# Attention masks written into the score banks by ScalarE and VectorE instead of added by a matmul

## The chip, the cores and the metric

One core of a Trainium2 chip runs the whole program. The metric is the time of one execution in microseconds, as the device measures it; the median of three runs is given. Engines: TensorE (PE), VectorE (DVE), ScalarE (ACT), GpSimd (POOL) and SyncE (SP), which issues most transfers.

## The reference, cut to what matters

There are 32 batches of 112 query rows and 375 keys, width 256, 16 heads of 16.

```
qh = heads(layernorm(x) @ wq + bq); kh = heads(ctx @ wk + bk); vh = heads(ctx @ wv + bv)
logits = qh . kh / sqrt(16) + mask * (-1e9)
x = x + softmax(logits) @ vh @ wo + bo
x = x + moe(layernorm(x))        # rms norm, top-1 of 8 experts, 256 -> 1024 -> 256
```

The mask is one 112 x 375 array for all batches and heads. The expert layer and its routing follow when all batches are through; the change does not touch them.

## The kernel before, in words

The attention part is a software pipeline. A step works on several batches at once: batch(-2) is normalised, batch(-1) gets its keys and queries, batch(0) gets values, scores and row maxima, batch(1) gets transposed scores, exponentials and the product with the values, batch(2) its output projection, batch(3) its centring. `Step.batch(lag)` is the step's number less the lag. Each engine has its own list in program order (`step`, on TensorE `step_front` and `step_back`), and waits on semaphores. Four steps are peeled, then a loop of two steps a round runs to batch 27, and the last are peeled again.

The heads go in four quads of four. For each quad TensorE computes four scores with the query rows as output rows (`scores`, L1230, four banks `shared_bank`), VectorE takes each row's masked maximum (`row_maxima`, L1725, four instructions a quad). `bank_free(st, quad, r)` makes TensorE wait for maximum r of a quad before it writes that bank again: `project_keys` (L1307), `project_values` (L1321), `project_queries` (L1342) use the same banks. Maxima carry a minus sign.

The softmax needs the scores a second time, transposed (keys as output rows), with the row maximum subtracted and the mask added. The keys are three chunks of up to 128 (c = 0, 1, 2), each with a bank `scoreT_bank[c]`. Keys and queries are split in a high and a low 16-bit part; `GROUPS` lists the four pairs of parts, which SP stacks on 4 x 32 partitions (`k_stack`, `q_stack`, from `k_spill` and `q_spill` in DRAM), so that one matmul of 128 contraction rows gives all four products. For a quad and a chunk `scores_transposed` does one matmul for maxima and mask (L1256, 448 columns) and two for the products (L1250, 224 columns). The maxima get there so: when all 16 of a batch are done, TensorE transposes them with rows of the identity beside them (`transpose_maxima`, L1241), VectorE multiplies them by a pattern into `max_rows` (`spread_maxima`, L1736), and the stationary `mask_keys` holds ones and the scaled mask.

ScalarE takes the exponentials from the banks (`exponentials`, L959, three a quad), besides copies and the high parts (`keys_high` L976, `queries_high` L984). TensorE multiplies them by the values (`values`, L1291). In the middle of the step VectorE turns the queries' projection into gate logits and residual: `queries_low` (L1676), `gate_of_x`, `add_residual` (L1761 to L1770, of which L1766 raises gate_added and L1770 ends the statistics). `scores(3)` waits for gate_added. L922 is ScalarE's first copy of the identity into a bank, L1629 a VectorE copy of the opening, L807 GpSimd's fill of pattern rows.

## Time and profile before

| what | us |
|---|---|
| median of 3 runs (819.22 to 823.25) | 821.84 |
| the profiled execution | 820.71 |
| its span, first to last instruction | 819.0 |
| TensorE busy in the span | 757.8 |
| VectorE, ScalarE, GpSimd busy | 584.0, 436.3, 562.6 |

The span is shorter than the execution's time, as start and end lie around it. Busy times are sums over a program with stages of different kinds: the attention loop runs until about 579 us, then comes the routing, then the expert layer from about 640 us.

### The profile page before, as it was taken

To read this page: it belongs to the slowest core of one execution; us is meant where nothing else is said; L and a number is where in the kernel's file an instruction comes from. 1 tells how busy PE (TensorE), PEld (TensorE's weight loads), DVE (VectorE), ACT (ScalarE), POOL (GpSimd) and SP (SyncE) were. 2 spreads that over 40 slices of the span, in tenths; PEclk is the share of its full clock that TensorE was granted. 3 is DMA by queue.
4 is the path that set the end of the run, shared out by engine and by line. 5 is a ranking of instruction groups with operands and counts; after the bars stand their busy time and mean duration, and the time that the engine had idled before them with its cause. 6 is when DMAs were issued, how large, how long until landed. Compare 5 with 4: busy or idle time off the path is not lost.

```text
span 819.0 us, 27441 instructions
## 1 busy us (share of the span) xinstructions
PE 757.8 (93%) x8200; PEld 520.2 (64%) x8201; DVE 584.0 (71%) x1858; ACT 436.3 (53%) x1032; POOL 562.6 (69%) x788
## 2 busy tenths in 40 slices
PE   4699999999999999999999999998419999999995
PEld 3466666666666666666666666665218777777773
DVE  4767777777778777777777777775466777777654
ACT  3266666666666666666666666655304333333341
POOL 4677676777667776677677777665527777777661
PEclk9799999999999999999999999999759999999999
DMA  6677666777667776678776788654152222323330
GB/s 174 182 189 196 193 168 182 196 199 207 165 179 191 196 211 196 187 202 211 217 209 180 204 209 224 186 159 110 53 226 71 83 82 84 87 82 85 77 74 12
DMA packets 107885, 129.78 MB, mean 158 GB/s; under 512 B 14045, under 2 KB 98039, under 8 KB 107320
## 3 DMA queue, kind: packets, MB, share of 16 engines
q1 hardware_dynamic: 100840, 115.98, 52.4%
q0 software_dynamic: 6160, 12.88, 5.5%
q8 instruction: 27, 0.44, 0.2%
q10 hardware_dynamic: 832, 0.27, 0.2%
q14 instruction: 26, 0.21, 0.1%
HBM read 93.94 MB, written 36.06 MB: 159 GB/s over the span
## 4 chain that ended last, share of the span: by engine, by line
PE 88%; DVE 4%; issue 3%; POOL 2%; DMA 1%; ACT 1%; DVEq 0%; ACTq 0%; POOLq 0%
PE ps L1518 12%; PE ps L1291 10%; PE ps L1256 9%; PE ps L1307 9%; PE ps L1250 8%; PE ps L1321 8%; PE ps L1541 7%; PE ps L1230 5%; PE ps L1342 4%; PE ps L1544 4%; PE ps L1370 4%; PE ps L1356 2%; PE ps L1345 1%; PE ps L1503 1%; PE ps L1241 1%
## 5 line engine op out<-in xcount | busy, mean ns | idle before, releaser
L959 ACT ACTIVATE arena_b<-ps 128x448 f32<-128x448 f32 (+1 forms) x384 | 194.0, 540 | 115.3 <-PE ps L1250 87.6
L1725 DVE CUSTOM_DVE_ANT_0 arena_w<-ps,arena_w 112x375 bf16<-112x375 f32 x256 | 140.1, 547 | 74.3 <-PE ps L1230 67.5
L1725 DVE CUSTOM_DVE_ANT_0 arena_b<-ps,arena_w 112x375 bf16<-112x375 f32 x256 | 139.5, 545 | 0.0
L1256 PE MATMUL ps<-arena_b,arena_w 128*128 128x448 bf16 x384 | 131.8, 358 | 0.4 <-DVE arena_b L1736 0.4
L1250 PE MATMUL ps<-arena_b 128*128 128x224 f16 x768 | 131.9, 260 | 0.0
L1117 ACT ACTIVATE arena_b<-ps,b_sb 128x256 f32<-128x256 f32 (+1 forms) x168 | 63.1, 437 | 122.5 <-PE ps L1518 122.5
L1518 PE MATMUL ps<-arena_b,w_parts 128*128 128x256 f16 (+1 forms) x1008 | 103.5, 256 | 1.6 <-DVE arena_b L1936 1.6
L716 POOL TENSOR_TENSOR arena_w<-arena_w 128x448 f16<-128x448 f16 x64 | 65.7, 1048 | 51.8 <-ACT arena_w L984 51.7
L1250 PEld LDWEIGHTS ps<-arena_b 128*128 128x128 f16 x768 | 72.8, 98 | 41.8 <-issue 6.0
L1291 PE MATMUL ps<-arena_b 128*17 128x112 f32 (+1 forms) x3072 | 99.1, 261 | 0.0
L1518 PEld LDWEIGHTS ps<-arena_b,w_parts 128*128 x1008 | 87.0, 97 | 15.2 <-issue 2.0
L1541 PE MATMUL ps<-arena_w,arena_b 128*128 x280 | 92.1, 379 | 0.0
L722 POOL TENSOR_TENSOR arena_b<-arena_b 128x512 f16<-128x512 f32 x64 | 55.8, 872 | 50.0 <-ACT arena_b L968 50.0
L1291 PEld LDWEIGHTS ps<-arena_b 128*17 128x17 f32 (+1 forms) x3072 | 66.0, 97 | 22.9 <-issue 17.8
L1321 PE MATMUL ps<-arena_w,arena_b 128*128 128x256 f16 x576 | 79.6, 274 | 0.8 <-DVE arena_b L1725 0.8
L1307 PE MATMUL ps<-arena_b,arena_w 128*128 128x375 f16 x384 | 75.0, 333 | 3.9 <-DVE arena_b L1725 3.9
L1544 PE MATMUL ps<-arena_w,arena_b 128*128 x280 | 76.3, 273 | 0.0
L1321 PEld LDWEIGHTS ps<-arena_w,arena_b 128*128 128x128 f16 x576 | 53.9, 98 | 12.8 <-DVE arena_b L1725 7.4
L1307 PEld LDWEIGHTS ps<-arena_b,arena_w 128*128 128x128 f16 x384 | 33.3, 100 | 40.3 <-issue 15.6
L875 POOL DMA_INDIRECT arena_b<-centred_rows,arena_b x35 | 36.0, 1028 | 31.6 <-DVE arena_b L1911 16.7
L976 ACT ACTIVATE arena_b<-ps,arena_w 128x375 f16<-128x375 f32 x64 | 36.8, 576 | 38.1 <-PE ps L1307 38.1
L895 POOL DMA_INDIRECT out<-arena_b x35 | 38.2, 1092 | 24.0 <-DVE arena_b L1972 14.6
(209 smaller groups left out, 1389.2 us busy)
## 6 DMA issues: line engine op xcount, KB each, us to landing
arena_b<-k_spill SPq DMA_DIRECT2D x128, 192.0 KB, 3.8
arena_b<-in_L_ffn_W SPq DMA_DIRECT2D x64, 256.0 KB, 4.3
arena_b<-q_spill SPq DMA_DIRECT2D x128, 112.0 KB, 4.3
k_spill<-arena_b SPq DMA_DIRECT2D x32, 384.0 KB, 2.6
arena_b<-in_ctx SPq DMA_DIRECT2D x32, 375.0 KB, 4.6
arena_w<-in_x SPq DMA_DIRECT2D x64, 112.0 KB, 4.4
q_spill<-arena_w SPq DMA_DIRECT2D x32, 224.0 KB, 2.1
w_spill<-arena_b SPq DMA_DIRECT2D x16, 256.0 KB, 2.7
```

The lines of the kernel that those rows point to most:

```text
L716: pool.tensor_tensor(q_parts[par][:, part], q_split[:, part].unsqueeze(2).to_broadcast([P, DT, 2, T]), rows, ALU.mult).then_inc(q_parts_re ...
L959: nc.scalar.activation(probsT[u % PROB_BUFFERS][0:n], scoreT_bank[c][0:n, 0:QUAD * T], ACT.Exp, scale=1.0 / SCALE_SCORES).then_inc(probs_r ...
L1117: last = nc.scalar.activation(h_act[g % H_BANKS][:, i * n:(i + 1) * n], ps[:, 1 + g % H_BANKS, i * n:(i + 1) * n], ACT.Silu, bias=b1_sb[:, ...
L1250: mm = pe.matmul(scoreT_bank[c][:, 2 * i * T:2 * (i + 1) * T], k_stack[par][:, r, j, c * P:(c + 1) * P], q_stack[par][:, r, j].rearrange(" ...
L1256: return pe.matmul(scoreT_bank[c][:, 0:QUAD * T], mask_keys[:, quad, c, :], max_rows[par].rearrange("p h t -> p (h t)"), start=start, stop ...
L1291: mm = pe.matmul(out_bank[32 * r:32 * r + VW, quad * T:(quad + 1) * T], v_aug[par][0:n, c, QUAD * quad + r, :], probsT[u % PROB_BUFFERS][0 ...
L1307: mm = pe.matmul(bank[:, 0:S], wk_parts[:, w_part, k, j * P:(j + 1) * P], ctx_parts[par][:, c_part, k, 0:S], start=k == 0 and n == 0, stop ...
L1321: mm = pe.matmul(bank[:, (c % 2) * D:(c % 2 + 1) * D], ctx_parts[par][:, c_part, k, c * P:(c + 1) * P], wv_parts[:, w_part, k, :], start=k ...
L1518: mm = pe.matmul(ps[:, 1 + g % H_BANKS, c * n:(c + 1) * n], w1_parts[:, w_part, bass.ds(e, 1), k, f * P:(f + 1) * P].rearrange("p o f -> p ...
L1541: pe.matmul(ps[:, 5 + t % 2, :].rearrange("p (s d) -> p s d", s=2), hidden_high, w2_parts[:, bass.ds(e, 1), f // 2, :, f % 2, :].rearrange ...
L1544: mm = pe.matmul(ps[:, 5 + t % 2, D:2 * D], hidden_low, w2_parts[:, bass.ds(e, 1), f // 2, 0, f % 2, :].rearrange("p o d -> p (o d)"), sta ...
L1725: nc.vector.tensor_tensor_reduce(out=masked_scores[r % 2], in0=shared_bank[r][0:T, 0:S], in1=mask_bias, scale=-1.0, scalar=3.4e38, op0=ALU ...
```

## The change

GROUPS loses the pair low x low. In its place the fourth block of the stacks has one row (row 96): 32768 in the key stack, the scaled maxima in the query stack, so that the products subtract the maxima. The transpose of the maxima is split in halves of eight heads (8 x 112); ScalarE copies each half to SBUF and SP moves it into row 96. The mask is no longer a matmul for chunks 0 and 1: after a quad's exponential of chunk 0 ScalarE copies the mask of 448 columns into that bank for the next quad, after that of chunk 1 VectorE does so, and the products add to what stands there. Chunk 2 keeps a matmul. In the opening the mask rows are no longer loaded and scaled four times; the mask is transposed by TensorE instead, and GpSimd fills row 96 of both key stacks.

```diff
-GROUPS = ((0, 0), (0, 1), (1, 0), (1, 1))
+GROUPS = ((0, 0), (0, 1), (1, 0))
+MAX_ROW = 32 * len(GROUPS)
+MAX_SCALE = 32768.0
+SEEDED = 2
...
+            def move_maxima(st, lag, j):
+                b, par = st.batch(lag), st.parity(lag)
+                wait_apart(sp, max_copied[j], b + 1, sp_passed)
+                sp.dma_start(q_stack[par][MAX_ROW:MAX_ROW + 1, :, j].rearrange("o r a t -> o (r a) t"),
+                             max_rows[j]).then_inc(max_moved[j], 16)
...
+                if st.exists(1):
+                    move_maxima(st, 1, 1)
                 if st.exists(-1) and st.exists(-3):
...
+                if st.exists(0):
+                    move_maxima(st, 0, 0)
                 if st.exists(-1):
...
-                for g in range(QUADS):
-                    first = slice(32 * g, 32 * g + QUAD)
-                    pool.memset(mask_keys[first, g].rearrange("p c k -> p (c k)"), 1.0).then_inc(patterns_ready, 1)
-                pool.wait_ge(patterns_ready, 3 * QUADS)
+                for par, words in enumerate(k_stack_words):
+                    pool.wait_ge(patterns_ready, par + 1)
+                    pool.memset(words[MAX_ROW:MAX_ROW + 1].bitcast(F16), MAX_SCALE).then_inc(patterns_ready, 1)
+                pool.wait_ge(patterns_ready, N_PATTERNS)
...
+            def seed_masks(st, quad):
+                if quad < QUADS - 1 or st.exists(0):
+                    b = st.batch(1)
+                    if not st.in_loop and b == 0 and quad == 0:
+                        act.wait_ge(b1_copied, 2)
+                    act.wait_ge(probs_ready, UNITS * b + CHUNKS * quad + 1)
+                    nc.scalar.activation(scoreT_bank[0][:, 0:QUAD * T].rearrange("p (h t) -> p h t", h=QUAD),
+                                         mask_seeds[:, 0].unsqueeze(1).to_broadcast([P, QUAD, T]), ACT.Copy
+                                         ).then_inc(mask_seeded[0], 1)
+
+            def copy_maxima(st, lag, j):
+                act.wait_ge(maxT_ready[j], st.batch(lag) + 1)
+                nc.scalar.activation(max_rows[j], max_bank[j], ACT.Copy, scale=1.0 / MAX_SCALE).then_inc(max_copied[j], 1)
...
-                    exponentials(st, 0, (0, 1))
+                    exponentials(st, 0, (0,))
+                    copy_maxima(st, 1, 1)
+                    exponentials(st, 0, (1,))
                 if st.exists(-1):
                     keys_high(st.batch(-1), st.parity(-1), 0)
                 if st.exists(1):
                     exponentials(st, 0, (2,))
+                    seed_masks(st, 0)
...
-                    exponentials(st, 1, (0, 1, 2))
+                    exponentials(st, 1, (0,))
+                    seed_masks(st, 1)
+                    exponentials(st, 1, (1, 2))
...
-                    exponentials(st, 2, (0, 1, 2))
+                    exponentials(st, 2, (0,))
+                    seed_masks(st, 2)
+                    exponentials(st, 2, (1, 2))
+                if st.exists(-1):
+                    act.wait_ge(queries_ready, st.batch(-1) + 1)
+                if st.exists(0):
+                    copy_maxima(st, 0, 0)
                 if st.exists(-1):
                     queries_high(st.batch(-1))
...
-                    exponentials(st, 3, (0, 1, 2))
+                    exponentials(st, 3, (0,))
+                    seed_masks(st, 3)
+                    exponentials(st, 3, (1, 2))
...
+                    pe.wait_ge(max_copied[0], b + 1)
                     if st.exists(2):
                         pe.wait_ge(x1_ready, st.batch(2) + 1)
                         pe.wait_ge(gate_added, st.batch(2) + 1)
...
-            def transpose_maxima(st):
-                pe.wait_ge(max_ready, H * (st.batch(0) + 1))
...
-                pe.transpose(max_bank[:, 0:T], maxima, ident[0:T, 0:T]).then_inc(maxT_ready, 1)
+            def transpose_maxima(st, lag, j):
+                b = st.batch(lag)
+                if j == 0:
+                    bank_free(st, 2, 0)
+                else:
+                    pe.wait_ge(max_ready, H * (b + 1))
...
+                    wait_count(pe, probs_ready, UNITS * b)
+                pe.transpose(max_bank[j], maxima[:, HPT * j:HPT * (j + 1)], ident[0:T, 0:T]).then_inc(maxT_ready[j], 1)
...
-                    for c in chunks:
-                        wait_count(pe, probs_ready, UNITS * b + c - (CHUNKS - 1))
-                        products(c, True)
-                    pe.wait_ge(max_rows_ready, b + 1)
-                    for c in chunks:
-                        maxima_and_mask(c, False).then_inc(scoresT_ready, 1)
-                else:
-                    for c in chunks:
+                if quad % 2 == 0 and 0 in chunks:
+                    pe.wait_ge(max_moved[quad // 2], 16 * (b + 1))
+                for c in chunks:
+                    in_place = c < SEEDED and (st.in_loop or b > 0 or quad > 0)
+                    if in_place:
+                        pe.wait_ge(mask_seeded[c], QUADS * b + quad)
+                    else:
+                        if c == CHUNKS - 1 and quad == 0:
+                            pe.wait_ge(max_copied[1], b + 1)
                         wait_count(pe, probs_ready, UNITS * b + CHUNKS * quad + c - (CHUNKS - 1))
-                        maxima_and_mask(c, True)
-                        products(c, False).then_inc(scoresT_ready, 1)
+                        pe.matmul(scoreT_bank[c][:, 0:QUAD * T], mask_parts[:, c * P:(c + 1) * P],
+                                  spread_ident.rearrange("p h t -> p (h t)"), start=True, stop=False,
+                                  skip_group_check=True)
+                    for i in range(2):
+                        r = (2 * quad + i) % PAIRS
+                        mm = pe.matmul(scoreT_bank[c][:, 2 * i * T:2 * (i + 1) * T].rearrange("p (a t) -> p a t", a=2),
+                                       k_stack[par][0:MAX_ROW + 1, r, quad // 2, c * P:(c + 1) * P],
+                                       q_stack[par][0:MAX_ROW + 1, r, quad // 2],
+                                       start=False, stop=i == 1, skip_group_check=True)
+                    mm.then_inc(scoresT_ready, 1)
...
                     scores_transposed(st, 0, (0, 1))
+                    transpose_maxima(st, 1, 1)
...
                     scores_transposed(st, 2, (1, 2))
+                if st.exists(0):
+                    transpose_maxima(st, 0, 0)
                 if st.exists(-1):
                     project_queries(st)
...
                     values(st, 1, 3)
-                if st.exists(0):
-                    transpose_maxima(st)
...
+            def seed_masks(st, quad):
+                if quad < QUADS - 1 or st.exists(0):
+                    b = st.batch(1)
...
+                    wait_apart(dve, probs_ready, UNITS * b + CHUNKS * quad + 2, dve_passed)
+                    nc.vector.tensor_copy(scoreT_bank[1][:, 0:QUAD * T].rearrange("p (h t) -> p h t", h=QUAD),
+                                          mask_seeds[:, 1].unsqueeze(1).to_broadcast([P, QUAD, T])
+                                          ).then_inc(mask_seeded[1], 1)
...
                 if st.exists(2):
                     divide_heads(st)
+                if st.exists(1):
+                    seed_masks(st, 0)
                 if st.exists(0):
                     row_maxima(st, 1)
...
                     keys_low(st.batch(-1), st.parity(-1), 1)
+                if st.exists(1):
+                    seed_masks(st, 1)
                 if st.exists(0):
                     row_maxima(st, 2)
...
                     add_residual(st)
+                if st.exists(1):
+                    seed_masks(st, 2)
                 if st.exists(0):
                     row_maxima(st, 3)
-                if st.exists(0):
-                    spread_maxima(st)
+                if st.exists(1):
+                    seed_masks(st, 3)
```

## Rows read from the trace of the kernel before

**Rows 1.** Windows: stretch, length, busy of PE, PEld, DVE, ACT, POOL; clock, DMA share, GB/s.

```profile
300.00:400.00 100.00, 99.27 (x1204) 66.15 (x1202) 75.78 (x274) 65.71 (x154) 71.61 (x106) 1.00 0.75 204
```

**Rows 2.** Timeline of TensorE, one step: start us, duration us, line, shapes.

```profile
314.16 0.37 PE L1230 MATMUL ps<-arena_b,arena_w 32*112 32x375 f16 x4
...
315.46 1.13 PE L1307 MATMUL ps<-arena_b,arena_w 128*128 128x375 f16 x6
...
317.89 0.35 PE L1256 MATMUL ps<-arena_b,arena_w 128*128 128x448 bf16 x1
318.08 0.35 PE L1250 MATMUL ps<-arena_b 128*128 128x224 f16 x2
318.37 0.77 PE L1291 MATMUL ps<-arena_b 128*17 128x112 f32 x24
319.07 0.37 PE L1230 MATMUL ps<-arena_b,arena_w 32*112 32x375 f16 x4
...
320.27 1.13 PE L1307 MATMUL ps<-arena_b,arena_w 128*128 128x375 f16 x6
...
323.28 0.37 PE L1230 MATMUL ps<-arena_b,arena_w 32*112 32x375 f16 x4
...
324.47 1.15 PE L1342 MATMUL ps<-arena_w 128*128 128x112 f32 x8
...
327.98 0.37 PE L1230 MATMUL ps<-arena_b,arena_w 32*112 32x375 f16 x4
...
329.17 0.83 PE L1321 MATMUL ps<-arena_w,arena_b 128*128 128x256 f16 x6
...
330.82 0.31 PE L1241 MATMUL ps<-ident,arena_b 112*128 112x112 f32 x1
331.08 0.37 PE L1230 MATMUL ps<-arena_b,arena_w 32*112 32x375 f16 x4
```

**Rows 3.** Timeline of TensorE: first score group of the first and of batch 31's step.

```profile
57.12 0.37 PE L1230 MATMUL ps<-arena_b,arena_w 32*112 32x375 f16 x4
...
553.18 0.37 PE L1230 MATMUL ps<-arena_b,arena_w 32*112 32x375 f16 x4
```

**Rows 4.** Timeline of VectorE, same step, and idle before with its releaser.

```profile
326.59 0.57 DVE L1676 SCALAR_TENSOR_TENSOR arena_w<-ps,arena_w 128x112 f16<-128x112 f32 x2 [0.77 <-ACT arena_w L984]
...
327.55 0.15 DVE L1766 TENSOR_TENSOR gate_logits<-ps,gate_logits 112x8 f32 x1
...
328.25 0.18 DVE L1770 BATCH_NORM_AGGREGATE arena_b<-arena_b 112x2 f32<-112x6 f32 x1 [0.15 <-DVE arena_b L1768]
328.55 0.55 DVE L1725 CUSTOM_DVE_ANT_0 arena_w<-ps,arena_w 112x375 bf16<-112x375 f32 x1
...
331.25 0.62 DVE L1736 TENSOR_TENSOR arena_b<-ps,arena_w 128x448 bf16<-128x448 f32 x1 [0.74 <-PE ps L1241]
```

**Rows 5.** Timeline of ScalarE, same step.

```profile
316.78 0.58 ACT L976 ACTIVATE arena_b<-ps,arena_w 128x375 f16<-128x375 f32 x1 [0.48 <-PE ps L1307]
317.25 0.54 ACT L959 ACTIVATE arena_b<-ps 119x448 f32<-119x448 f32 x1
...
325.96 0.60 ACT L984 ACTIVATE arena_w<-ps,arena_w 128x112 f16<-128x112 f32 x2 [0.80 <-PE ps L1345]
```

**Rows 6.** Timeline of the opening, three engines: copies and fills.

```profile
4.25 0.60 ACT L922 ACTIVATE ps<-ident 128x512 f32<-128x512 f32 x1
...
15.43 0.24 DVE L1629 COPY arena_w<-arena_w 128x224 f32<-128x224 f32 x1
...
25.59 1.80 POOL L807 MEMSET arena_w<- 4x384 bf16 x4 [1.08 <-DVE arena_w L1657]
```

**Rows 7.** SP's issues, and DMA issues of 331 to 348: KB, us to landing.

```profile
315.53 1.77 SPq L572 DMA_DIRECT2D arena_b<-q_spill  x4
...
arena_b<-q_spill SPq DMA_DIRECT2D x4, 112.0 KB, 4.3
```

More of the change, by code:

```diff
@@ L300, in build @@
         v_aug = [carve("b", P, CHUNKS, H, VW) for _ in range(2)]
-        mask_rows = q_stack_words[1][:, 2 * P:2 * P + KEYS]
         probsT = [carve("b" if i < 2 else "a", P, QUAD * T) for i in range(PROB_BUFFERS)]
         masked_scores = [carve("ab"[i], T, (S + 1) // 2).bitcast(BF16)[:, 0:S] for i in range(2)]
-        maxima = carve("a", T, P)
-        max_rows = [carve("a", P, QUAD * T // 2).bitcast(BF16).rearrange("p (h t) -> p h t", h=QUAD) for _ in range(2)]
+        maxima = carve("a", T, H)
+        max_rows = [carve("a", HPT, T // 2).bitcast(F16) for _ in range(DT)]
         oT = carve("b", P, 4, T)
@@ L426, in build @@
         x_tail_loaded = sem("x_tail_loaded")
-        mask_cleared = sem("mask_cleared")
-        mask_loaded = sem("mask_loaded")
+        mask_seeded = [sem(f"mask_seeded{c}") for c in range(SEEDED)]
         ln1_stats = sem("ln1_stats")
@@ L455, in build @@
         max_ready = sem("max_ready")
-        maxT_ready = sem("maxT_ready")
-        max_rows_ready = sem("max_rows_ready")
+        maxT_ready = [sem(f"maxT_ready{j}") for j in range(DT)]
+        max_copied = [sem(f"max_copied{j}") for j in range(DT)]
+        max_moved = [sem(f"max_moved{j}") for j in range(DT)]
         scoresT_ready = sem("scoresT_ready")
@@ L830, in step, with spread_identity @@
                     context_low(st.batch(-2), st.parity(-2), 1)
-            def fixed_columns():
-                for g in range(QUADS):
-                    first = slice(32 * g, 32 * g + QUAD)
-                    pool.tensor_copy(head_rows[first], ident[first, 32 * g:32 * g + QUAD]).then_inc(patterns_ready, 1)
-                    pool.wait_ge(patterns_ready, 2 * g + 1)
-                    pool.tensor_copy(maxima[:, 32 * g + QUAD:32 * (g + 1)], ident[0:T, QROWS * g:QROWS * (g + 1)]
-                                     ).then_inc(patterns_ready, 1)
-                    pool.wait_ge(patterns_ready, 2 * g + 2)
+            def spread_identity():
+                pool.tensor_copy(spread_ident, ident[0:T, 0:T].unsqueeze(1).to_broadcast([T, QUAD, T])
+                                 ).then_inc(patterns_ready, 1)
             opening = Step(-1)
-            fixed_columns()
             for i in range(len(CTX_SPANS)):
@@ L1175, in transpose_b1, with transpose_masks @@
                              ).then_inc(b1T_ready, 1)
+            def transpose_masks():
+                pe.wait_ge(mask_ready, R_MASK_BIAS)
+                for c in range(SEEDED):
+                    mm = pe.transpose(seed_bank[:, c * T:(c + 1) * T], mask_bias[:, c * P:(c + 1) * P], ident[0:T, 0:T])
+                mm.then_inc(b1T_ready, 1)
             def out_bias():
@@ L1652, in keep_pairs, with mask_stationary @@
                                             ).then_inc(pair_keep_ready, 1)
-            def scale_masks():
-                dve.wait_ge(mask_loaded, 16 * QUADS)
-                for g in range(QUADS):
-                    nc.vector.tensor_scalar(mask_keys[:, g].rearrange("p c k -> p (c k)"), mask_rows, NEG_BIG, SCALE_SCORES,
-                                            ALU.mult, ALU.mult).then_inc(mask_ready, 1)
+            def mask_stationary():
+                dve.wait_ge(mask_ready, R_MASK_BIAS)
+                nc.vector.tensor_copy(mask_parts[:, 0:S], mask_bias).then_inc(mask_ready, 1)
+            def seed_masks(st, quad):
+                if quad < QUADS - 1 or st.exists(0):
+                    b = st.batch(1)
+                    if not st.in_loop and b == 0 and quad == 0:
+                        dve.wait_ge(b1_copied, 2)
+                    wait_apart(dve, probs_ready, UNITS * b + CHUNKS * quad + 2, dve_passed)
+                    nc.vector.tensor_copy(scoreT_bank[1][:, 0:QUAD * T].rearrange("p (h t) -> p h t", h=QUAD),
+                                          mask_seeds[:, 1].unsqueeze(1).to_broadcast([P, QUAD, T])
+                                          ).then_inc(mask_seeded[1], 1)
             def add_out_bias():
@@ L1712, in row_maxima @@
                 b = st.batch(0)
-                if quad == 0:
-                    wait_count(dve, maxT_ready, b)
                 j, a = quad // 2, quad % 2
+                if a == 0:
+                    wait_count(dve, maxT_ready[j], b)
                 for r in range(QUAD):
-                    head = HPT * j + 2 * r + a
-                    column = 32 * (head // QUAD) + head % QUAD
+                    column = HPT * j + 2 * r + a
                     if r == 0:
@@ L1728, in row_maxima @@
                         accum_out=maxima[:, column:column + 1]).then_inc(max_ready, 1)
-            def spread_maxima(st):
-                b, par = st.batch(0), st.parity(0)
-                if not st.in_loop and b == 0:
-                    dve.wait_ge(patterns_ready, 2 * QUADS)
-                wait_count(dve, scoresT_ready, UNITS * (b - 1) if st.in_loop or b > 1 else 0)
-                dve.wait_ge(maxT_ready, b + 1)
-                nc.vector.tensor_tensor(max_rows[par], max_bank[:, 0:T].unsqueeze(1).to_broadcast([P, QUAD, T]),
-                                        head_rows.unsqueeze(2).to_broadcast([P, QUAD, T]), ALU.mult
-                                        ).then_inc(max_rows_ready, 1)
             def centre(st):
```

98 lines of the change are left out of this document (45 added, 53 removed).

## The prediction

> **What bounds the kernel now.** I read the windows first, then one step of the loop engine by engine in the timeline, then the queue of transfers. In the middle of the loop TensorE is busy 99.27 of 100 us at the full granted clock, while VectorE has 75.78, ScalarE 65.71 and GpSimd 71.61 [rows 1]. Read so, TensorE is the bound and every matmul taken away is time won. But a busy TensorE in this profile also covers the modelled tails of pipelined matmuls, so the step has to be read from starts. I call the starts of the four score groups L1230 of a step s0 to s3. In the step from 314.16 [rows 2] the starts are s0 314.16, project_keys(0) 315.46, s1 319.07, project_keys(1) 320.27, s2 323.28, project_queries 324.47, s3 327.98, project_values(2) 329.17, next s0 331.08. That cuts 16.92 us into 1.30, 3.61, 1.20, 3.01, 1.19, 3.51, 1.19 and 1.91. From the first s0 of a full step (57.12) to that of batch 31 (553.18) lie 29 steps in 496.06 us, 17.11 each [rows 3].
>
> The three 1.19 to 1.20 are the point. After each score group stands a matmul that reuses the first score bank and so waits for the first row maximum of that quad. VectorE starts that maximum 0.57 us after the group (327.98 to 328.55), it takes 0.55, and TensorE goes on 0.07 after its end, at 329.17 [rows 2, 4]. The transposed scores of chunks 1 and 2 stand inside this stretch; making them shorter does not move its end. So the 0.19 us of a mask matmul (317.89 to 318.08 [rows 2]) can be won only where no such wait follows.
>
> The Trainium skill (Perfetto Trace Analysis, Identifying the Most-Contended Engine) says that matmul busy share is no measure of TensorE's headroom, and that weight-load busy share is a better one. The trace agrees: weight loads are busy 66.15 of the same 100 us [rows 1]. By the busy share the change would end near 780 us (below), by the page's measure TensorE has room and the waits decide.
>
> **The change, section by section of a step.** Removed on TensorE: 8 of 12 mask matmuls, 8 x 0.19 = 1.52 us. The dropped fourth group changes no column count, so no matmul gets shorter; two of eight stack transfers go.
>
> *Prices.* The trace has no copy of 448 words from SBUF into a bank by VectorE. Below lies the SBUF-to-SBUF copy of 224 in 0.24 [rows 6], so some 0.40 for 448; above the 448-column product from a bank, 0.62 [rows 4]. A bank is on one side here too, so I take 0.54, nearer the second. For ScalarE's copy the bounds are 0.41, an estimate from 375 columns in 0.58 and 448 in 0.54 [rows 5] with a quarter taken off, and 0.60 for 512 columns into a bank [rows 6]; I take 0.54. For the copy of 8 x 112 maxima: nothing to 0.30, half of the pair of 128 x 112 in 0.60 [rows 5]; I take 0.20. For one small transpose: nothing to the 0.26 from L1241 to the next group [rows 2]; I take 0.25.
> The Trainium skill (VectorE: DVE Perf Modes, Why PSUM operands drop a tier) says that a copy with one side in PSUM loses the double rate of SBUF copies, which fits the upper price. The trace shows the double rate only between SBUF tiles; of a copy into a bank it shows nothing. By the double rate the sum below would be 0.14 a step less.
>
> 1. s0 to project_keys(0): spread_maxima no longer stands ahead of row_maxima(0), so this becomes the same wait as elsewhere, 0.57 + 0.62 = 1.19. Behind it fit the scores, four products and the new transpose of the second half of the maxima. Now 1.30 here, more in other steps.
> 2. project_keys(0) to s1: the chunk 0 mask goes, but scores_transposed(1, chunk 0) now waits for ScalarE's seed, which stands behind keys_high and the third exponential. keys_high starts 1.32 after project_keys (315.46 to 316.78), the exponential 0.47 later and takes 0.54 [rows 5]; starts overlap by about 0.1; then 0.54 of seed and 0.07 to TensorE: 2.84. Products and values follow, 0.29 + 0.70 [rows 2]: 3.82. TensorE alone would need 3.61 - 0.19 = 3.42. Cost 0.21 instead of a gain. Queued behind the waiting products are the values and s1.
> 3. s1 to project_keys(1): 1.19. VectorE's seed of chunk 1 fills an idle stretch ahead of row_maxima(1) and costs nothing; without that cover, 0.54.
> 4. project_keys(1) to s2: 3.01 - 0.19 = 2.82. Here the seed is ready, as ScalarE wrote it right after the exponential of quad 1, and this is the one clean gain.
> 5. s2 to project_queries: 1.19 plus the transpose of the first half, which waits for the same maximum: 1.44.
> 6. project_queries to s3: s3 waits for gate_added. ScalarE gets to queries_high 1.49 later (324.47 to 325.96), now behind copy_maxima, + 0.20; VectorE starts 0.63 later (326.59) and ends L1766 at 327.70, + 1.11; + 0.07 [rows 2, 4, 5]. Sum 3.50, where TensorE without the mask would take 3.32. No gain.
> 7. s3 to project_values(2): VectorE now puts its seed between the statistics L1770 and row_maxima(3). L1766 ends at 327.70 and L1770 at 328.43, 0.73 later; + 0.54 seed + 0.62 to the first maximum = 1.89 after gate_added, 1.82 after s3 instead of 1.19. Cost 0.63. TensorE's own products of chunk 1 wait for the same seed.
> 8. project_values(2) to the next s0: 1.91 less the transpose that left, 0.26: 1.65.
>
> Sum: 1.19 + 3.82 + 1.19 + 2.82 + 1.44 + 3.50 + 1.82 + 1.65 = 17.43 us, against 17.11: + 0.32. Over 29 steps 9.3 us.
>
> Outside these steps: the mask's four row transfers and four copies go from the opening, two transposes and small copies come, and GpSimd fills row 96 of both stacks. Four fills of 384 columns take 1.80 [rows 6]; by columns (3072 each) the two would take up to 7 us. They run in the first step and their first reader is a step later, so I count nothing; uncovered they would cost up to 7 less the 1.80 that goes, 5 us. The first half's row is moved by SP ahead of q_spill, some 5 us before its reader. The second half stands behind six stack transfers, where eight now take 0.44 us each to issue (four in 1.77), with 4.3 us median to landing [rows 7]: about 7 us after s0, its reader at s0 + 8.0. Nothing, but with little room.
>
> The profiled execution took 820.71 us (span 819.0), the median of the runs 821.84. 820.7 + 9.3 = **830 us**.
>
> Bounds of the unknown costs per step: with all prices at their low end 17.43 - 0.14 - 0.13 - 0.25 - 0.20 = 16.71, 809 us; at the high end (+ 0.08 + 0.06 + 0.01 + 0.10, and 0.13 if TensorE goes on 0.2 instead of 0.07 after ScalarE's seed) 17.81, 841 us.
>
> **The rivals.**
> (a) *The seeds are ready in time, the 1.19 us waits stay.* Sections 2, 6 and 7 then fall to 3.42, 3.32 and 1.19: 16.22 a step, 0.89 less, 29 x 0.89 = 26: about 795 us. For it: ScalarE and VectorE have 24 to 34% idle. Against: idle time elsewhere does not help, the seed of quad 2 stands behind gate_added in program order. It decides if VectorE reaches that seed 0.6 us earlier than I read.
> (b) *TensorE is the bound after all.* All 1.52 us less a 0.25 us transpose on 32 batches: 41 us, 780. For it the busy share; against it the three equal 1.19.
> (c) *Only one of the two stalls appears, or the prices lie at their low end.* Without section 7's 0.63 the step is 16.80, 812 us; cheap prices give 809; small overlaps more bring it to 821. This is also the case in which the change does almost nothing.
> (d) *The moved row comes late.* If the second half lands 0.5 us or more after s0 + 8.0, each step adds that: 845 us and more.
>
> **How the numbers follow.** Forecast 0.55, (a) 0.12, (b) 0.04, (c) 0.22, (d) 0.07. The likeliest gives 830 (its own range 823 to 841). The range 805 to 843 leaves out (a), (b) and part of (d), 0.2 together. About 0.5% (4 us) is what a measurement can tell from no change: below 817.7 lie (a), (b) and a third of (c), 0.24; within it the rest of (c) and the low edge of the forecast, 0.21; above 0.55.
>
> **What would show it.** After the change: 8 L1256-like matmuls fewer a batch; the distance from s1, s2 to the next reuse of the bank still about 1.2; s3 to project_values(2) about 1.8, with VectorE's seed just ahead of row_maxima(3); TensorE idle ahead of the quad 1 products, released by ScalarE's seed; steps of 17.3 to 17.5. Steps near 16.2 would make (a) right, TensorE waits on a transfer (d). It would be wrong above all if VectorE's seed did not hold up row_maxima(3).

## The result and the profile after

| | before | after |
|---|---|---|
| median, us | 822.27 (819.22 to 823.25, 5 runs) | 837.93 (836.85 to 842.79, 5 runs) |
| ratio | | 1.0209 (95%: 1.0188 to 1.0229) |
| profiled execution and its span | 820.71, 819.0 | 842.79, 840.9 |
| mean step, first s0 to batch 31's s0, 29 steps | 17.11 | 17.68 |

The change makes the kernel 2.1% slower, 15.7 us by the medians. The direction, the place and the largest stall were forecast; the size was not: 830 us meant +1.0%, and the measured loss is twice that.

First the windows of the same stretch, for [rows 1] (stretch, length, busy of PE, PEld, DVE, ACT, POOL, clock, DMA share, GB/s).

```profile
300.00:400.00 100.00, 88.63 (x1117) 59.99 (x1116) 83.73 (x281) 75.32 (x182) 69.14 (x99) 1.00 0.60 174
```

TensorE went from 99.27 to 88.63 us of 100 and does fewer instructions, at the same clock of 1.00. The work has left TensorE; VectorE has 8 us and ScalarE 10 us more. The step grew all the same.

TensorE's timeline of one step (score groups are L1282 now, products L1327, for [rows 2]).

```profile
203.45 0.37 PE L1282 MATMUL ps<-arena_b,arena_w 32*112 32x375 f16 x4
...
204.81 1.12 PE L1359 MATMUL ps<-arena_b,arena_w 128*128 128x375 f16 x6 [0.40 <-DVE arena_w L1785]
...
207.63 0.36 PE L1327 MATMUL ps<-arena_b 97*128 97x224 f16 x2 [0.21 <-ACT ps L983]
...
208.63 0.37 PE L1282 MATMUL ps<-arena_b,arena_w 32*112 32x375 f16 x4
...
209.82 1.13 PE L1359 MATMUL ps<-arena_b,arena_w 128*128 128x375 f16 x6
...
212.98 0.37 PE L1282 MATMUL ps<-arena_b,arena_w 32*112 32x375 f16 x4 [0.26 <-issue]
...
214.17 0.26 PE L1297 MATMUL ps<-ident,arena_w 112*8 112x112 f32 x1
214.27 1.12 PE L1394 MATMUL ps<-arena_w 128*128 128x112 f32 x8
...
217.85 0.37 PE L1282 MATMUL ps<-arena_b,arena_w 32*112 32x375 f16 x4 [0.28 <-DVE gate_logits L1816]
219.05 0.36 PE L1327 MATMUL ps<-arena_b 97*128 97x224 f16 x2 [0.82 <-DVE ps L1717]
...
219.64 0.82 PE L1373 MATMUL ps<-arena_w,arena_b 128*128 128x256 f16 x6
...
221.36 0.37 PE L1282 MATMUL ps<-arena_b,arena_w 32*112 32x375 f16 x4
```

The first and the last start of the 29 steps in the same timeline, for [rows 3]: 512.66 us, 17.68 a step.

```profile
61.94 0.37 PE L1282 MATMUL ps<-arena_b,arena_w 32*112 32x375 f16 x4
...
574.60 0.37 PE L1282 MATMUL ps<-arena_b,arena_w 32*112 32x375 f16 x4
```

In the step the brackets now name the stalls: ScalarE's seed (0.21), VectorE's seed (0.82), gate_added (0.28), and an idle 0.26 before s2 for which no releaser is named. The eight sections, as the prediction cuts a step, are these (us; means of 27 steps after 80 us, worked out from the starts):

| section | before | forecast | after |
|---|---|---|---|
| 1 s0 to project_keys(0) | 1.43 | 1.19 | 1.30 |
| 2 to s1 | 3.61 | 3.82 | 3.80 |
| 3 to project_keys(1) | 1.20 | 1.19 | 1.19 |
| 4 to s2 | 3.02 | 2.82 | **3.05** |
| 5 to project_queries | 1.19 | 1.44 | 1.28 |
| 6 to s3 | 3.52 | 3.50 | 3.60 |
| 7 to project_values(2) | 1.19 | 1.82 | 1.76 |
| 8 to the next s0 | 1.96 | 1.65 | 1.72 |
| sum | 17.11 | 17.43 | 17.71 |

VectorE around s2 and s3 of the same step (for [rows 4]), and GpSimd's instruction beside the centre.

```profile
211.09 1.19 DVE L1793 TENSOR_SCALAR arena_w<-arena_w,arena_b 112x256 f32<-112x256 f32 x1
212.19 0.60 DVE L1729 SCALAR_TENSOR_TENSOR arena_b<-ps,arena_w,arena_b 128x375 f16<-128x375 f32 x1
...
217.44 0.16 DVE L1816 TENSOR_TENSOR gate_logits<-ps,gate_logits 112x8 f32 x1
...
218.36 0.63 DVE L1717 COPY ps<-arena_w 128x448 f32<-128x448 f32 x1
218.90 0.54 DVE L1785 CUSTOM_DVE_ANT_0 arena_w<-ps,arena_w 112x375 bf16<-112x375 f32 x1
```

```profile
211.03 1.09 POOL L717 TENSOR_TENSOR arena_w<-arena_b,arena_w 128x512 f32 x1 [0.18 <-POOL arena_w L715]
```

The page's groups of the two seeds (busy us, mean ns of one, idle before):

```profile
L1717 DVE COPY ps<-arena_w 128x448 f32<-128x448 f32 x127 | 78.8, 621 | 2.2 <-ACT arena_b L969 1.3
...
L983 ACT ACTIVATE ps<-arena_w 128x448 f32<-128x448 f32 x127 | 70.0, 551 | 3.0
```

Two things are to be seen. The seed at 218.36 stands ahead of the first maximum at 218.90, as forecast: section 7. And keys_low(1), L1729, for which s2 waits, starts only as centre, L1793, ends; that one instruction takes 1.19 us, and it began 0.06 us behind an instruction of GpSimd. s2 (212.98) starts 0.19 us after keys_low(1) ends (212.79), and it does so in all 24 steps of the loop. In the loop of the kernel before that distance is 0.19 to 0.52, and TensorE is never idle ahead of s2. These are its centre and its keys_low(1) in the step of [rows 2]:

```profile
321.53 0.94 DVE L1743 TENSOR_SCALAR arena_w<-arena_w,arena_b 112x256 f32<-112x256 f32 x1
322.40 0.60 DVE L1668 SCALAR_TENSOR_TENSOR arena_b<-ps,arena_w,arena_b 128x375 f16<-128x375 f32 x1
```

keys_low(1) ends at 323.00 there, and s2 starts at 323.28: against 0.19 the cover is 0.1 us.

ScalarE in the same step (for [rows 5]): keys_high, third exponential, seed of quad 0; later the copy of maxima and queries_high.

```profile
206.13 0.58 ACT L1006 ACTIVATE arena_b<-ps,arena_w 128x375 f16<-128x375 f32 x1 [0.87 <-PE ps L1359]
206.60 0.54 ACT L969 ACTIVATE arena_b<-ps 119x448 f32<-119x448 f32 x1
207.03 0.55 ACT L983 ACTIVATE ps<-arena_w 128x448 f32<-128x448 f32 x1
...
215.73 0.25 ACT L990 ACTIVATE arena_w<-ps 8x112 f16<-8x112 f32 x1 [0.96 <-PE ps L1397]
215.89 0.56 ACT L1014 ACTIVATE arena_w<-ps,arena_w 128x112 f16<-128x112 f32 x2
```

ScalarE is idle for 0.87 us ahead of keys_high and does the seed behind it: the order costs TensorE its 0.21 us.

### The profile page after: what moved, and what is told of

It reads as the page before. It is cut to its first block, busy times and chain, and to the rows that moved or that the text cites. A ratio compares the mean times of both kernels' runs of the same rounds, so it can differ in the third digit from the quotient of the medians.

```text
span 840.9 us, 27693 instructions
## 1 busy us (share of the span) xinstructions
PE 723.9 (86%) x7980; PEld 502.7 (60%) x7981; DVE 639.5 (76%) x1948; ACT 505.4 (60%) x1224; POOL 568.6 (68%) x779
## 4 chain that ended last, share of the span: by engine, by line
PE 66%; DVE 13%; issue 11%; ACT 6%; DMA 1%; ACTq 1%; DVEq 1%; POOL 0%; POOLq 0%
PE ps L1572 11%; PE ps L1359 9%; PE ps L1343 8%; PE ps L1595 7%; PE ps L1327 6%; PE ps L1373 5%; PE ps L1282 4%; PE ps L1598 4%; PE ps L1394 4%; DVE arena_w L1785 3%; DVE ps L1717 3%; ACT arena_b L969 2%; ACT ps L983 2%; ACT arena_w L1014 2%; PE ps L1322 2%
## 5 line engine op out<-in xcount | busy, mean ns | idle before, releaser
L969 ACT ACTIVATE arena_b<-ps 128x448 f32<-128x448 f32 (+1 forms) x384 | 196.3, 537 | 61.6 <-PE ps L1327 58.9
L1327 PE MATMUL ps<-arena_b 97*128 97x224 f16 x768 | 133.9, 262 | 32.2 <-DVE ps L1717 24.7
L1327 PEld LDWEIGHTS ps<-arena_b 97*128 97x128 f16 x768 | 62.4, 98 | 87.6 <-DVE ps L1717 41.0
L732 POOL TENSOR_TENSOR arena_b<-arena_b 128x512 f16<-128x512 f32 x64 | 55.8, 872 | 70.3 <-ACT arena_b L998 69.6
L1717 DVE COPY ps<-arena_w 128x448 f32<-128x448 f32 x127 | 78.8, 621 | 2.2 <-ACT arena_b L969 1.3
L983 ACT ACTIVATE ps<-arena_w 128x448 f32<-128x448 f32 x127 | 70.0, 551 | 3.0
L1282 PE MATMUL ps<-arena_b,arena_w 32*112 32x375 f16 x512 | 48.2, 365 | 19.7 <-DVE gate_logits L1816 8.8
L1373 PEld LDWEIGHTS ps<-arena_w,arena_b 128*128 128x128 f16 x576 | 56.5, 99 | 7.5 <-DVE arena_w L1785 1.4
```

The source lines that it names most:

```text
L969: nc.scalar.activation(probsT[u % PROB_BUFFERS][0:n], scoreT_bank[c][0:n, 0:QUAD * T], ACT.Exp, scale=1.0 / SCALE_SCORES).then_inc(probs_r ...
L983: nc.scalar.activation(scoreT_bank[0][:, 0:QUAD * T].rearrange("p (h t) -> p h t", h=QUAD), mask_seeds[:, 0].unsqueeze(1).to_broadcast([P, ...
L1282: mm = pe.matmul(shared_bank[r][0:T, 0:S], q_parts[par][rows, 0, j, a, :], k_parts[par][rows, 0, j, 0:S], start=True, stop=True)
L1327: mm = pe.matmul(scoreT_bank[c][:, 2 * i * T:2 * (i + 1) * T].rearrange("p (a t) -> p a t", a=2), k_stack[par][0:MAX_ROW + 1, r, quad // 2 ...
L1373: mm = pe.matmul(bank[:, (c % 2) * D:(c % 2 + 1) * D], ctx_parts[par][:, c_part, k, c * P:(c + 1) * P], wv_parts[:, w_part, k, :], start=k ...
L1717: nc.vector.tensor_copy(scoreT_bank[1][:, 0:QUAD * T].rearrange("p (h t) -> p h t", h=QUAD), mask_seeds[:, 1].unsqueeze(1).to_broadcast([P ...
```

## The experiments

Times are medians; ratios are to the kernel before on the same chip. Its medians there are 820.5, 820.8 and 820.8 us, so the kernel after, at 1.0209, stands at about 838.

**One move at a time, from the kernel after.** VectorE's seed of quad 2:

```diff
                     row_maxima(st, 2)
+                if st.exists(1):
+                    seed_masks(st, 2)
                 if st.exists(-1):
                     queries_low(st.batch(-1))
...
                     add_residual(st)
-                if st.exists(1):
-                    seed_masks(st, 2)
```

> The kernel after, with one change: VectorE's seed of quad 2 stands between row_maxima(2) and queries_low, where VectorE is idle for 0.97 us a step in the kernel after, and no longer between the statistics and row_maxima(3). Theory (the steps are set by the waits for the first maximum, and this seed of 0.62 us holds up the fourth): s3 to project_values(2) falls from 1.76 to about 1.2 and the exponentials of quad 3 come earlier, so that s0 to project_keys(0) falls from 1.30 to about 1.2; 0.65 a step, 29 steps, 19 us: about 819 us, the time before. Rival 1 (VectorE's load is what costs, wherever the seed stands): project_queries to s3 grows by what s3 to project_values(2) loses, 838 us. Rival 2 (TensorE's own work sets the step): 838 us too, with s3 to project_values(2) shorter and the next sections longer.

820.55 us, ratio 1.0003 (0.9984 to 1.0023), as the theory had it. Section 7 is 1.19, section 6 stays 3.60, the step is 17.15. Section 1 stayed at 1.30, so that part of the expectation missed. VectorE's load is unchanged; the 17 us lay in the place of one instruction. VectorE's rows now show the seed in the old gap, and the maximum right after the statistics; TensorE goes on 1.18 after s3:

```profile
378.44 0.62 DVE L1717 COPY ps<-arena_w 128x448 f32<-128x448 f32 x1
379.49 0.58 DVE L1737 SCALAR_TENSOR_TENSOR arena_w<-ps,arena_w 128x112 f16<-128x112 f32 x2 [0.43 <-ACT arena_w L1014]
...
381.43 0.55 DVE L1785 CUSTOM_DVE_ANT_0 arena_w<-ps,arena_w 112x375 bf16<-112x375 f32 x1
```

```profile
380.86 0.37 PE L1282 MATMUL ps<-arena_b,arena_w 32*112 32x375 f16 x4 [0.29 <-DVE gate_logits L1816]
...
382.04 0.83 PE L1373 MATMUL ps<-arena_w,arena_b 128*128 128x256 f16 x6
```

ScalarE's seed of quad 0:

```diff
                     exponentials(st, 0, (1,))
+                    seed_masks(st, 0)
                 if st.exists(-1):
                     keys_high(st.batch(-1), st.parity(-1), 0)
                 if st.exists(1):
                     exponentials(st, 0, (2,))
-                    seed_masks(st, 0)
```

> The kernel after, with one change: ScalarE's seed of quad 0 stands ahead of keys_high(0), where ScalarE is idle for 0.8 us a step, instead of behind the third exponential. Theory: the 0.21 us for which TensorE waits on that seed goes, and project_keys(0) to s1 falls from 3.80 to 3.42 to 3.6 (3.42 is TensorE's own work; the lower end is not reached if keys_low(0) or the heads' division is late for s1): 0.2 to 0.38 a step, 29 steps, 6 to 11 us, 827 to 832 us. Rival (that section is set by keys_high and keys_low of the next keys, not by the seed): no change, 838 us.

823.95 us, ratio 1.0032 (1.0008 to 1.0056). The theory holds for section 2 (3.44), and there is more: section 4 fell too, from 3.05 to 2.87 (some 5 us of the 14 gained), though nothing there was moved. The reason is in VectorE's and GpSimd's rows of this run:

```profile
378.26 0.41 DVE L1793 TENSOR_SCALAR arena_w<-arena_w,arena_b 112x256 f32<-112x256 f32 x1
```

```profile
378.39 1.23 POOL L717 TENSOR_TENSOR arena_b<-arena_b 128x512 f16<-128x512 f32 x1
```

The centre now starts 0.13 us ahead of GpSimd's instruction instead of 0.06 behind it. It takes 0.41 us instead of 1.19, and GpSimd's takes 1.23 instead of 1.09. So the order decides which of the two is stretched, though a bare lead in the rows is not enough. In two steps of the same run the centre starts 0.10 and 0.09 us ahead and still takes 1.33 and 1.32; with leads of 0.11 us and more it takes 0.41. One of the two:

```profile
309.22 1.33 DVE L1793 TENSOR_SCALAR arena_w<-arena_w,arena_b 112x256 f32<-112x256 f32 x1
```

```profile
309.32 1.09 POOL L717 TENSOR_TENSOR arena_b<-arena_b 128x512 f16<-128x512 f32 x1
```

The centre behind keys_low(1):

```diff
+                if st.exists(1):
+                    seed_masks(st, 1)
+                if st.exists(-1):
+                    keys_low(st.batch(-1), st.parity(-1), 1)
                 if st.exists(3) and (st.in_loop or st.base != B + 2):
                     centre(st)
-                if st.exists(-1):
-                    keys_low(st.batch(-1), st.parity(-1), 1)
-                if st.exists(1):
-                    seed_masks(st, 1)
```

> The kernel after, with one change: in VectorE's third stretch the order is seed(1), keys_low(1), centre instead of centre, keys_low(1), seed(1). Theory for the section that was forecast at 2.82 and came out at 3.05 (s2 waits for keys_low(1), which stands behind a centre of 1.09 us mean): project_keys(1) to s2 falls to 2.82 to 2.85; the centre then ends about when s2's first bank is full, so s2 to project_queries grows by 0 to 0.15. Net 0.1 to 0.23 a step, 29 steps, 3 to 7 us: 831 to 835 us. Rival (keys_high on ScalarE, or values and products on TensorE, set s2): project_keys(1) to s2 stays at 3.05, 838 us or later.

833.65 us, ratio 1.0154 (1.0130 to 1.0178). Section 4 is 2.83, the forecast 2.82, and section 5 stays at 1.29. The step is 17.49, and 29 x 0.22 is 6.4 us. The median shows 4 us, as it lies between 831.4 and 831.5 in two executions and 835.8 and 835.9 in two; the profiled one, 835.94, opened late, at 44.06 (see the end). This undoes the term that failed.

The fills of row 96:

```diff
-                if not st.in_loop and st.base == 0:
-                    fixed_rows()
...
+                if not st.in_loop and st.base == 0:
+                    fixed_rows(0)
                 if st.exists(-1):
                     mask_queries(st)
+                if not st.in_loop and st.base == 0:
+                    fixed_rows(1)
```

> The kernel after, with one change: GpSimd's two fills of row 96, 2.68 us each, stand before and after mask_queries of the first step, where GpSimd is idle for 3.13 and 2.71 us, instead of between split_w1 and queries_rstd. Theory (the fills hold up queries_rstd, x, and with it TensorE in the first step): the first s0 of a full step comes at 40 to 41 us instead of 43.85, the rest is unchanged: 834 to 835 us. Rival (the opening is longer by the new transposes, copies and transfers, or by the lower granted clock there): 43.5 or later, 838 us.

839.14 us, ratio 1.0222 (1.0205 to 1.0238), so the theory falls: the median gained nothing. The first s0 came at 39.09. With the fills where the change put them it came at 39.29 in the run with VectorE's seed moved and at 43.68 in the one with ScalarE's. The 4.3 us by which the profiled execution after opened later differ between executions, and in those that open at 39 us the fills cost nothing, as forecast. The late openings are taken up at the end.

**What masks cost TensorE, from the kernel before.** The matmul for maxima and mask of one chunk is left out for quads 1 to 3, in one run for the second chunk and in one for the first. Mask and maxima are then not applied there. The edit for the second chunk:

```diff
-                        maxima_and_mask(c, True)
-                        products(c, False).then_inc(scoresT_ready, 1)
+                        if c != 1:
+                            maxima_and_mask(c, True)
+                        products(c, False, c == 1).then_inc(scoresT_ready, 1)
```

> The kernel before, with the mask matmuls of the second chunk left out for quads 1 to 3 (their mask and maxima are not applied in that chunk): three matmuls of 0.19 us a step, all between a score group and the matmul that waits for the first row maximum. Theory: those waits absorb them, the 1.19 us stay: 0 a step, 822 us (820 to 823). Rival (a TensorE busy 99% is the bound): 3 x 0.19 x 29 = 16 us less, 806 us.

820.85 us, ratio 1.0000 (0.9991 to 1.0009). Three of twelve mask matmuls a step are worth nothing; every section is as before. The 1.19 us waits absorb them.

> The kernel before, with the mask matmuls of the first chunk left out for quads 1 to 3 (their mask and maxima are not applied in that chunk): three matmuls of 0.19 us a step, each in the stretch between project_keys(0), project_keys(1) or project_queries and the next score group, where no maximum is waited for. Theory: quad 1's comes off in full (0.19), quad 2's in part, as s2 waits for keys_low(1) behind the centre (3.02 to about 2.88), quad 3's almost in full, 0.19 (gate_added is ready 0.02 later): 0.5 a step, 29 steps, 15 us: 807 us (804 to 811). Rival 1 (VectorE's and ScalarE's chains set all of these stretches): 820 or more. Rival 2 (TensorE alone is the bound): 806, as for the second chunk; the two kernels together tell.

816.55 us, ratio 0.9943 (0.9928 to 0.9957): 4 us instead of 15. Section 2 fell by 0.19 in full; section 4 did not fall (3.07), its centre takes 1.09 us; section 6 did not fall at all (3.52). Rows of that run, VectorE and TensorE around s3:

```profile
376.12 0.16 DVE L1767 TENSOR_TENSOR gate_logits<-ps,gate_logits 112x8 f32 x1
```

```profile
376.56 0.37 PE L1230 MATMUL ps<-arena_b,arena_w 32*112 32x375 f16 x4 [0.20 <-issue]
```

gate_added ends at 376.28 and s3 starts 0.28 us later with TensorE idle. So s3 hung on VectorE's chain before the change already.

The same with keys_low(1) ahead of the centre:

> The kernel before with the first chunk's mask matmuls of quads 1 to 3 left out (as in the earlier run: their mask and maxima are not applied there) and, in addition, keys_low(1) ahead of the centre on VectorE. Theory (without the second edit the section to s2 did not fall, 3.02 to 3.07, as keys_low(1) behind a centre of 1.09 us took TensorE's place; s3 follows gate_added by 0.28 us and not by 0.07, so it cannot fall at all): project_keys(1) to s2 is 2.82, project_queries to s3 stays at 3.49 to 3.52: 0.24 x 29 = 7 us less than that run, about 809.5 us. Rival (a slower step elsewhere takes it back): 814 to 817.

809.07 us, ratio 0.9860 (0.9844 to 0.9876), as the theory had it. Section 4 is 2.83, section 6 is 3.52.

**No seed at all, from the kernel after.** The two seed_masks do nothing, the products start their banks, and the mask is not applied in chunks 0 and 1.

> The kernel after, without any seed: the products of chunks 0 and 1 start their banks themselves, and the mask is not applied in these two chunks. Theory: what the seeds cost is all in the stalls they put ahead of the products and of row_maxima(3). Without them project_keys(0) to s1 is 3.42, s3 to project_values(2) 1.2, s0 to project_keys(0) 1.2, project_queries to s3 3.4 to 3.5 (gate_added), and project_keys(1) to s2 stays at 3.0 because keys_low(1) behind the centre does not hang on seeds: 3.42 + 1.2 x 4 + 0.1 + 3.0 + 3.5 + 1.7 = 16.5 a step, 1.2 less than after, 29 x 1.2 = 35 us: about 803 us. Rival (the new transposes, copies and row transfers cost as much as the seeds): 815 to 838 us. If project_keys(1) to s2 falls to 2.82 here, the centre is not what holds s2.

803.95 us, ratio 0.9801 (0.9781 to 0.9822), a step of 16.55: all the loss is in what hangs on the seeds. But section 4 is 2.83 and not 3.0, and the inference that I had tied to this was wrong: the centre has a mean of 0.43 us in this run, as GpSimd's work lies elsewhere against it. Its length is not a property of the centre.

**GpSimd alone, from the kernel after:**

```diff
-                if st.exists(0):
-                    split_w2(st)
                 if st.exists(1):
                     residual(st)
                 if st.exists(-2):
                     context_low(st.batch(-2), st.parity(-2), 0)
+                if st.exists(0):
+                    split_w2(st)
```

> The kernel after with one change on GpSimd alone: split_w2 (three instructions of 1.04 to 1.09 us) stands behind residual and the first context_low instead of ahead of them, so that GpSimd is not splitting while VectorE centres. No other engine's program changes. Theory (the centre takes 0.41 us by itself, as in the run without seeds and the one with the early seed of quad 0, and in the kernel after it is stretched to 1.09 because GpSimd's instruction runs beside it): the centre falls to 0.4 to 0.6, project_keys(1) to s2 from 3.05 to 2.83, 29 x 0.22 = 6 us: 831 to 833 us. Rival (s2 is late for another reason on VectorE or ScalarE): centre at 1.0 or section at 3.05, 838 us. If mask_queries, now up to 0.5 us later, matters, project_values(2) to s0 or s0 to project_keys(0) grows.

852.58 us, ratio 1.0384 (1.0350 to 1.0419). The part that it was made for came out: in the loop the centre takes 0.41 us, and section 4 is 2.82 or 2.83 in about half of the steps (mean 2.97, against 3.05). But the time is 15 us worse. Section 1, which the expectation had named without a price, went from 1.30 to 1.83 in the mean: 29 x 0.53 = 15 us. GpSimd and TensorE in one of these steps:

```profile
166.22 0.62 POOL L732 TENSOR_TENSOR arena_b<-arena_b 128x238 f16<-128x238 f32 x1
```

```profile
164.84 0.37 PE L1282 MATMUL ps<-arena_b,arena_w 32*112 32x375 f16 x4 [0.36 <-POOL arena_w L726]
...
166.89 1.13 PE L1359 MATMUL ps<-arena_b,arena_w 128*128 128x375 f16 x6 [1.09 <-POOL arena_b L732]
```

project_keys(0), at 166.89, starts 0.05 us after GpSimd's second context_low (L732) has ended. In 17 of the loop's 24 steps this distance is 0.05 or 0.06 us; in the kernel after it is 0.49 to 0.63. That instruction is last in GpSimd's list, and all of the list is late now, as GpSimd waits for the transfer of residual's rows ahead of the moved split: 130.6 us in 24 waits between 100 and 540 us, against 1.8 us in the kernel after, where the split covers it. A second path opens in the later batches, which spill w2. GpSimd, SP and TensorE:

```profile
396.87 0.73 POOL L741 TENSOR_TENSOR arena_w<-arena_w 112x256 f32<-112x256 f32 x1 [6.13 <-DMA arena_w<-in_x]
...
400.75 1.09 POOL L717 TENSOR_TENSOR arena_b<-arena_b 128x512 f16<-128x512 f32 x1
```

```profile
402.56 0.68 SPq L563 DMA_DIRECT2D arena_b<-arena_w  x1
```

```profile
403.21 0.37 PE L1282 MATMUL ps<-arena_b,arena_w 32*112 32x375 f16 x4 [0.45 <-POOL arena_w L726]
...
404.50 0.55 PE L1327 MATMUL ps<-arena_b 97*128 97x224 f16 x4 [0.92 <-DMA arena_b<-arena_w]
```

SP waits for the split (over at 401.84) and only then moves the maxima's row, at 402.56; the next step's s0 waits for mask_queries, and its products wait 0.92 us for the row. This is a row that comes late, as in rival (d), though it is the first half's. In that step project_keys(0) still waits 0.11 us more for context_low, so the row alone does not set section 1. Section 2 of that step takes 5.10, for another reason: behind the two idle stretches TensorE's granted clock is 0.50 from 405.4 to 408.6, the lower of its two levels (1.2 GHz), and project_keys(0) takes 2.05 us instead of 1.12. This happened in two of the steps (5.10 and 4.97).

**Together.** Four moves (both seeds, centre, fills), then three (without the fills), then the three with the copy of the first half's maxima behind the normalization:

> The kernel after with all four moves at once: VectorE's seed of quad 2 ahead of queries_low, ScalarE's seed of quad 0 ahead of keys_high(0), centre behind keys_low(1), and the fills of row 96 in GpSimd's gaps. Theory: a step of 1.2 + 3.45 + 1.2 + 2.85 + 1.35 + 3.55 + 1.2 + 1.7 = 16.5 instead of 17.7, 29 x 1.2 = 35 us, and 3.5 us in the opening: about 800 us (797 to 812), faster than before by 2 to 3%. Rival (the idle time is filled and the moves collide: VectorE or ScalarE becomes the bound): the sum of the single moves is not reached, 812 to 830 us.

805.32 us, ratio 0.9794 (0.9781 to 0.9806), a step of 16.55.

> The kernel after with the three moves of the steady steps (VectorE's seed of quad 2 ahead of queries_low, ScalarE's seed of quad 0 ahead of keys_high(0), centre last), the fills of row 96 where the change put them. Theory (the fills cost nothing, as the run with them moved alone showed): 805 us, as with four moves. Rival (they cost 3 to 4 us of the opening): 809 us.

803.63 us, ratio 0.9787 (0.9775 to 0.9800), a step of 16.56: the fills cost nothing.

> The three moves, and ScalarE's copy of the first half's maxima behind queries_high and the normalization instead of ahead of queries_high; it waits until VectorE has read the bank that it shares with the projected queries. Theory (the 0.16 to 0.25 us of that copy stand in the chain queries_high, queries_low, gate_added, s3): project_queries to s3 falls from 3.60 to 3.45 to 3.5, 29 x 0.1 to 0.15 = 3 to 4 us: about 801 us. Rival (the copy now ends after gate_added and holds s3 or the third quad's exponentials itself): 3.60 or more, 805 or later.

803.71 us, ratio 0.9798 (0.9775 to 0.9821). Section 6 fell to 3.56 only, which cannot be told from the three moves by the time.

The windows of the version with three moves, all outputs computed:

```profile
300.00:400.00 100.00, 93.75 (x1183) 64.14 (x1182) 85.96 (x303) 80.05 (x194) 74.85 (x108) 1.00 0.67 192
```

VectorE and ScalarE do all seeds, and the step is that of the kernel without seeds. It beats before by 2.1% and after by 4.1% (0.9787 / 1.0209).

## Why the prediction was right, and where it was wrong

*What bounds the kernel* held. The 1.19 us waits absorb the second chunk's masks (1.0000), and rival (b), TensorE as the bound, is out: TensorE's busy time fell by 10.6 us of 100, and the kernel got slower.

*Sections 2 and 7*, the two stalls, came where they were forecast and in that size: 3.82 against 3.80, 1.82 against 1.76. Moving the two seeds gave back 14 us (some 5 of them in section 4) and 17 us. Section 2 also came by the path that was added up. In section 7 the size is in part luck. The sum ran through seed and first maximum to project_values(2). In the rows above TensorE goes on with its products at 219.05, 0.06 us after the seed's end, and works without a pause to project_values(2) at 219.64; the first maximum had ended at 219.44. By the path of the sum the section would have been 1.66. The sum reached 1.82 because s3 was put 0.07 us after gate_added and not 0.28, as section 6 shows below. That the products wait for the seed was said, but not priced.

VectorE's seed takes 0.62 us, not the 0.54 assumed: the upper bound was the price. The Trainium skill (VectorE: DVE Perf Modes, Why PSUM operands drop a tier) says that an operand in PSUM holds an fp32 instruction to the single rate. The trace agrees: 0.62 us for the seed's 448 columns, as for the 448-column product of [rows 4].

*Section 4 failed.* "Here the seed is ready ... and this is the one clean gain": 2.82 forecast, 3.05 measured, 0.23 a step or 6.7 us of the 7.9 us by which the time was missed. The seed was ready; s2 waits for something else, keys_low(1), which VectorE does behind the centre. I asked what the new instruction makes late, and not what else the section's end waits for once TensorE is quicker. Before, that chain was over only 0.1 us ahead of need in the step shown: without the first chunk's masks section 4 did not fall (3.07). Moving the centre brings 2.83 in the kernel after, and in the one before without those masks. That the section even grew is the centre's stretch from 0.91 us (mean before) to 1.09.

The Trainium skill (SBUF — State Buffer, Who interferes with whom) says that certain VectorE instructions, tensor_scalar among them, can use a port pair that GpSimd shares; the one that issues first holds it for its whole instruction, and the other stands still. The rows agree in the main: 0.41 us where the centre starts 0.11 us or more ahead of GpSimd's instruction or with GpSimd idle, and 1.19 where it starts 0.06 behind one of 1.09, with an end 0.16 us after that one's. The two steps with leads of 0.09 and 0.10 that took 1.32 and 1.33 are not explained by the starts in the rows. That GpSimd's instruction does the stretching is shown by split_late, where GpSimd's program alone was changed and the centre fell to 0.41; that it is the ports is the skill's explanation, and no run tells it from another conflict of the two engines.

*Section 6* was 0.10 short. The release of s3 was taken as 0.07 us after gate_added; rows 2 and 4 had 0.28 in them (327.70 to 327.98), which I put down to TensorE's mask. Without that mask s3 did not move. The chain is 1.49 + 0.63 + 1.11 + 0.28 = 3.51, and with the copy the section is 0.08 longer, not 0.20. Moving the copy took back 0.04 of this; the rest is open. *Section 5* has the opposite error: the small transpose costs 0.10, not 0.25. *Sections 1 and 8* are 0.11 and 0.07 long. Section 1 is 1.17 in most unrolled steps and 1.26 or 1.36 in the loop, with and without the moves; without seeds it is 1.26 in every step of the loop. There TensorE goes on 0.14 us after the first maximum, in the unrolled steps 0.06. Why was not tried.

The sum of these is 0.23 + 0.11 + 0.10 + 0.07 - 0.16 - 0.06 - 0.02 = 0.27 a step, 29 x 0.27 = 8 us, which is the distance of 830 from 837.9. *The moved row* cost nothing, as forecast, and *the opening* nothing in the median. *Rival (a)* is what three moves make of the change: 803.6 and not 795, mostly as section 6 does not fall to 3.32 (3.60).

## What to carry to other kernels

A section of a step ends with the latest of several waits: before counting a removed matmul as won, work out the next one in line to the tenth of a microsecond, as the cover may be no more than that. Put a new instruction of a helper engine where that engine idles in the row view, ahead of what it waits for, and not where the program reads well: here this turned 2.1% slower into 2.1% faster with the same work. A single engine's reordering can do harm through what stands behind it, on that engine and on others: in split_late the last instruction of GpSimd's own list came late, and so did SP's transfer.

## What the runs showed that was not expected

The centre of 112 x 256 takes between 0.41 and 1.33 us, as it starts ahead of GpSimd's instructions or beside them, and 0.1 us of start time decides. Once, in split_late, it takes 2.22, beside two of them.

The first s0 came at 39 to 41 us in eleven profiled executions and at about 44 in three (after, seed0_early, centre_last). In these three a small VectorE addition of the opening, 112 x 8, starts within 0.05 us of GpSimd's first split. It takes 2.01 to 2.08 us; in the other seven profiles that start from the kernel after it takes 0.15 or 0.16, with no split beside it, and in the four that start from the kernel before at most 1.02. keys_low and the s2 of the first step stand behind it. From the profile of the kernel after:

```profile
31.61 2.08 DVE L1761 TENSOR_TENSOR gate_logits<-gate_logits,arena_w 112x8 f32<-112x8 f32 x1
33.62 0.60 DVE L1729 SCALAR_TENSOR_TENSOR arena_b<-ps,arena_w,arena_b 128x375 f16<-128x375 f32 x1
```

```profile
31.64 1.04 POOL L714 TENSOR_TENSOR arena_b<-arena_b 128x512 f32<-128x512 f32 x1
32.63 1.04 POOL L715 TENSOR_TENSOR arena_w<-arena_b 128x512 f16<-128x512 f32 x1
```

```profile
34.32 0.37 PE L1282 MATMUL ps<-arena_b,arena_w 32*112 32x375 f16 x4 [2.52 <-issue]
```

In the kernel after the split stands behind the two fills (24.93 to 30.29). In the two profiled runs with the fills moved it lies elsewhere, and they opened at 39.09 and 40.83. So the fills may cost some 3 us in those executions where the split falls on that addition; one execution of each kind is no proof.
